# A two-batch attention, state-space and expert kernel: convolution on TensorE, other banks, and another order around the first batch's scans

### What does this kernel compute?

```python
x = x + cross_attention(layernorm(x), ctx_2048, mask)        # 2048 keys per batch, softmax, readout
x = x + ssm(layernorm(x))
x = x + ffn(layernorm(x))                                    # 16 experts, top 6, and a shared one

def ssm(x):                                                  # 512 channels, 16 states, 4 taps
    hidden, gate = split(x @ in_proj_w)
    h = depthwise_conv(hidden, conv_w)[..., :L] + conv_b
    hs = silu(h)
    dt, Bm, Cm = split(hs @ x_proj_w);  Bm, Cm, dt = rms(Bm), rms(Cm), rms(dt)
    dt = softplus(dt @ dt_proj_w + dt_proj_b)
    dA, dBu = exp(dt * -exp(A_log)), dt * hs * Bm
    s_t = dA_t * s_(t-1) + dBu_t;  y_t = sum_n s_t * C_t     # a scan over 128 positions
    return ((y + hs * D_param) * silu(gate)) @ out_proj_w
```

### What was edited?

The convolution's four taps become sixteen matmuls with diagonal matrices (`taps`, built on GpSimd) into PSUM; the first tap on ScalarE and the twelve VectorE operations are gone. The two bias vectors become matmuls of four rows. The banks are dealt out anew: the first batch's spread rows all pass through one bank (`tr_ps`), and the second batch's scores lie in banks 3, 2, 4 of `work` and in `acc_ps`. The orders of the engines' lists change: the second batch's softmax, transposes and readout now stand between the first batch's scans, and the two series of warm-up matmuls at that place are gone.

```diff
+        def sc_ps(b, j):
+            return acc_ps[:, :] if b and j == KB - 1 else work[:, (3, 2, 4)[j] if b else j, :]
+        def ro_ps(b):
+            return work[:, 3, 0:D] if b else tok_ps[:, 0:D]
+        conv_ps = xt_ps
-        bc_ps = [tr_ps, acc_ps]
+        def bc_ps(b, j):
+            return acc_ps if b and j % 2 else tr_ps
...
# GpSimd
+            def make_taps(k):
+                pool.wait_ge(s["half_ready"], 1)
+                lo, hi = CT // 2 * k, CT // 2 * (k + 1)
+                n = TAPS * (hi - lo)
+                g.tensor_tensor(taps[:, lo:hi].rearrange("p c k q -> p (c k) q"),
+                                ident[:, :].unsqueeze(1).to_broadcast([P, n, P]),
+                                half_sb[:, lo:hi, :].rearrange("p c k -> p (c k)").unsqueeze(2).to_broadcast([P, n, P]),
+                                ALU.mult).then_inc(s["taps_ready"], 1)
+            make_taps(0)
+            make_taps(1)
             rsqrt_var(1, 0)
             rsqrt_rms(0)
+            for m in range(4):
+                times_c(m)
             rsqrt_var(1, 1)
-            for m in range(7):
+            for m in range(4, 7):
                 times_c(m)
             rsqrt_rms(1)
...
# ScalarE
-            conv_head(0)
+            hpad_copy(0)
+            conv_tanh(0)
             gate_tanh(0)
-            conv_tanh(0)
             squares(0)
-            softmax_exp(1)
-            pT_copy(1, 2)
-            pT_copy(1, 3)
             softplus_exp(0)
             softplus_ln(0)
-            bc_copy(0, 3)
-            load_exp(0)
+            load_exp()
             decays(0, 0, 0)
-            bc_copy(0, 4)
-            bc_copy(0, 5)
-            decays(0, 0, 1)
             bc_copy(0, 6)
             bc_copy(0, 7)
+            decays(0, 0, 1)
             decays(0, 1, 0)
-            xT_copy(1, 1)
+            softmax_exp(1, 0, 2)
             decays(0, 1, 1)
-            conv_head(1)
-            gate_tanh(1)
+            softmax_exp(1, 2, 4)
+            pT_copy(1, 2)
             decays(0, 2, 0)
+            pT_copy(1, 3)
             decays(0, 2, 1)
             decays(0, 3, 0)
+            xT_copy(1, 1)
+            hpad_copy(1)
             decays(0, 3, 1)
             conv_tanh(1)
+            gate_tanh(1)
             squares(1)
-            bc_copy(1, 0)
             softplus_exp(1)
             yT_copy(0)
-            bc_copy(1, 1)
             softplus_ln(1)
-            bc_copy(1, 2)
-            bc_copy(1, 3)
-            load_exp(1)
+            load_exp()
             decays(1, 0, 0)
+            bc_copy(1, 3)
             bc_copy(1, 5)
...
# VectorE
             bank_max(1, 0)
-            bank_max(1, 1)
-            conv(0)
-            bank_max(1, 2)
-            bank_max(1, 3)
-            row_max(1)
+            silu_h(0)
+            gate_sum(0)
             normed(0)
             bc_high(0)
             dtT_copy(0)
             bc_low(0)
-            pT_copy(1, 0)
             partsT_copy(0)
-            dt_bias(0)
-            pT_copy(1, 1)
+            bank_max(1, 1)
             bc_copy(0, 0)
             bc_copy(0, 1)
             softplus_w(0)
             softplus_rounding(0)
+            softplus_base(0)
             bc_copy(0, 2)
-            softplus_base(0)
             softplus_dt(0, 0)
             softplus_dtu(0, 0)
             inputs(0)
             softplus_dt(0, 1)
             softplus_dtu(0, 1)
-            attn_sums(1)
+            bc_copy(0, 3)
+            bc_copy(0, 4)
+            bc_copy(0, 5)
+            bank_max(1, 2)
             recur(0)
+            bank_max(1, 3)
+            row_max(1)
             inputs(1)
-            residual1(1)
             recur(1)
             inputs(2)
-            norm1(1)
             recur(2)
+            attn_sums(1)
+            pT_copy(1, 0)
             inputs(3)
+            pT_copy(1, 1)
             recur(3)
             inputs(4)
             recur(4)
             inputs(5)
+            residual1(1)
             recur(5)
             inputs(6)
+            norm1(1)
             recur(6)
-            conv(1)
             inputs(7)
             recur(7)
+            silu_h(1)
+            gate_sum(1)
             normed(1)
...
             gated(0)
-            dt_bias(1)
             softplus_w(1)
             softplus_rounding(1)
             softplus_base(1)
-            residual2(0)
             softplus_dt(1, 0)
             softplus_dt(1, 1)
             softplus_dtu(1, 0)
             softplus_dtu(1, 1)
+            bc_copy(1, 0)
+            bc_copy(1, 1)
+            bc_copy(1, 2)
+            residual2(0)
             norm2(0)
             bc_copy(1, 4)
             inputs(8)
             recur(8)
...
# TensorE
+            def conv(b):
+                pe.wait_ge(s["half_ident_ready"], 1)
+                pe.wait_ge(ld_rows, 16)
+                pe.wait_ge(xT_ready, B + b + 1)
+                t_.matmul(conv_ps.rearrange("p (c t) -> p c t", c=CT), rows_sb[:, 0, :], half_rows, start=True, stop=False)
+                pe.wait_ge(s["taps_ready"], 2)
+                pe.wait_ge(s["hpad_ready"], b + 1)
+                for i in range(CT):
+                    for k in range(TAPS):
+                        last = t_.matmul(conv_ps[:, i * T:(i + 1) * T], taps[:, i, k, :], hpad[:, i, k:k + T],
+                                         start=False, stop=(i == CT - 1 and k == TAPS - 1))
+                last.then_inc(s["conv_ready"], 1)
...
             def spread(b, j):
-                if j == 1:
-                    pe.wait_ge(s["z_ready"], b + 1)
-                if j >= 2:
-                    pe.wait_ge(s["bc_odd" if j % 2 else "bc_even"], NBC // 2 * b + j // 2)
+                if j >= 1 + b:
+                    bc_one_copied(pe, b, j - 1 - b)
...
             scores(1, 0)
-            in_proj(0, 0)
+            in_proj(0)
+            gate_proj(0, 0)
+            conv(0)
+            gate_proj(0, 1)
+            dt_bias(0)
+            x_proj(0)
             scores(1, 1)
-            in_proj(0, 1)
+            turn_dt(0)
+            turn_parts(0)
+            dt_proj(0)
+            spread(0, 0)
             scores(1, 2)
+            spread(0, 1)
             scores(1, 3)
-            x_proj(0)
-            ... (transposes, readout and spread of before, two warm_up(4, ...))
-            in_proj(1, 0)
-            in_proj(1, 1)
-            for m in range(7):
-                sum_states(m)
+            for j in range(2, 8):
+                spread(0, j)
+            sum_states(0)
+            sum_states(1)
+            transposes(1, 0)
+            transposes(1, 1)
+            sum_states(2)
+            transposes(1, 2)
+            transposes(1, 3)
+            readout(1, 0, 8)
+            sum_states(3)
+            readout(1, 8, 8)
+            in_proj(1)
+            gate_proj(1, 0)
+            gate_proj(1, 1)
+            conv(1)
+            sum_states(4)
+            dt_bias(1)
             x_proj(1)
+            sum_states(5)
+            sum_states(6)
             turn_dt(1)
             turn_parts(1)
             sum_states(7)
```

More of the change, by code:

```diff
@@ L12, with build @@
 AX = mybir.AxisListType
-def build(nc, x, ctx_t, ctx_n, mask, in_w, chan, x_w, dt_w, out_w, gate_w, w13, w2, out):
+def build(nc, x, ctx_t, ctx_n, mask, in_w, chan, rows, x_w, dt_w, out_w, gate_w, w13, w2, out):
     P = 128
@@ L54, in build, with z_ps, z_tiles @@
         xt_ps, tok_ps = work[:, 4], work[:, 5]
-        ro_ps = tok_ps[:, 0:D]
         in_ps = work[:, 0:2].rearrange("p a k -> p (a k)")
         def y_ps(b, lo, hi):
-            return work[:, 0 if b and lo == CT - 1 else 2, lo * P:hi * P]
+            if not b:
+                return tok_ps[:, lo * P:hi * P]
+            return work[:, 0 if lo == CT - 1 else 2, lo * P:hi * P]
+        def sc_ps(b, j):
[3 more added lines that the diff above has]
+        conv_ps = xt_ps
+        def z_ps(b):
+            return work[:, 2] if b else tok_ps
+        def z_tiles(b):
+            return z_ps(b).rearrange("p (c t) -> p c t", c=CT)
         def yT_ps(b, lo, hi):
@@ L242, in pT_copied, with bc_one_copied @@
             eng.wait_ge(s["pT_dve" if j < KB // 2 else "pT_act"], KB // 2 * b + j % (KB // 2) + 1)
+        BC_ON_ACT = [(6, 7), (3, 5, 6, 7)]
+        BC_ON_DVE = [(0, 1, 2, 3, 4, 5), (0, 1, 2, 4)]
         def bc_copied(eng, b, n):
-            eng.wait_ge(s["bc_even"], NBC // 2 * b + (n + 1) // 2)
-            if n > 1:
-                eng.wait_ge(s["bc_odd"], NBC // 2 * b + n // 2)
+            for name, sets in (("bc_act", BC_ON_ACT), ("bc_dve", BC_ON_DVE)):
+                k = sum(j < n for j in sets[b])
+                if k:
+                    eng.wait_ge(s[name], b * len(sets[0]) + k)
+        def bc_one_copied(eng, b, j):
+            if j in BC_ON_ACT[b]:
+                eng.wait_ge(s["bc_act"], b * len(BC_ON_ACT[0]) + BC_ON_ACT[b].index(j) + 1)
+            else:
+                eng.wait_ge(s["bc_dve"], b * len(BC_ON_DVE[0]) + BC_ON_DVE[b].index(j) + 1)
```

(122 more changed lines are left out.)

177 lines of the change are left out of this document (77 added, 100 removed).

### What did one profiled run look like?

The page is one execution under the profiler, slowest core; times in us unless marked ns, Lnnn a source line. Parts: engine busy times, 40 slices in busy tenths (PEclk is TensorE's granted clock), DMA queues, the critical chain, the costliest instruction groups (busy, mean ns, idle before and its releaser), DMA issues. The chain is left out here.

```text
span 221.6 us, 2739 instructions
## 1 busy us (share of the span) xinstructions
PE 173.9 (78%) x860; PEld 133.4 (60%) x860; DVE 133.4 (60%) x252; ACT 110.4 (50%) x315; POOL 74.9 (34%) x57
## 2 busy tenths in 40 slices
PE   7999979799719916073858646989989978999993
PEld 7538843388607714072735333767777657999982
DVE  3624055679899399805367997476611277665640
ACT  2007005379936990110499913577625553667630
POOL 3000010010076444405020447455461176557620
PEclk9999999999955995555695875899999999999999
DMA  5999999960499000000000000000000000000000
GB/s 152 329 362 387 374 347 354 342 232 4 127 370 343 6 0 3 0 0 0 0 0 0 1 1 0 4 0 0 0 3 0 0 0 24 4 0 0 4 0 24
DMA packets 14704, 21.05 MB, mean 95 GB/s; under 512 B 1153, under 2 KB 9953, under 8 KB 14690
## 3 DMA queue, kind: packets, MB, share of 16 engines
q1 hardware_dynamic: 14690, 20.88, 28.4%
HBM read 20.61 MB, written 0.26 MB: 94 GB/s over the span
## 5 line engine op out<-in xcount | busy, mean ns | idle before, releaser
L822 DVE TENSOR_TENSOR_SCAN st<-dA,work 128x1024 f32<-128x1024 f32 x16 | 36.5, 2284 | 11.8 <-ACT dA L491 11.1
L491 ACT ACTIVATE dA<-dt_sb,negA_sb 128x127 f32<-128x127 f32 x128 | 38.7, 393 | 0.0
L1264 PE MATMUL work<-big,xT_sb 128*128 128x352 f32 x72 | 28.3, 526 | 2.9 <-issue 2.9
L506 ACT ACTIVATE ffn_buf<-work 128x176 f32<-128x176 f32 x36 | 11.4, 316 | 35.3 <-PE work L1264 22.4
L1285 PE MATMUL acc_ps<-big,ffn_buf 128*128 128x256 f32 (+1 forms) x108 | 26.5, 381 | 1.0 <-ACT ffn_buf L541 1.0
L361 POOL TENSOR_TENSOR st<-st,probs 128x1024 f32<-128x1024 f32 x8 | 18.8, 2350 | 22.8 <-DVE work L812 12.5
L361 POOL TENSOR_TENSOR st<-st,bc 128x1024 f32<-128x1024 f32 x8 | 18.8, 2353 | 15.6 <-DVE work L812 14.4
L370 POOL TENSOR_TENSOR w_lo<-big,w_hi 128x704 fp32r<-128x704 f32 x9 | 19.6, 2181 | 10.7 <-ACT w_hi L523 8.5
L340 POOL TENSOR_SCALAR ve<-mv 128x1 f32<-128x1 f32 x6 | 1.8, 293 | 59.7 <-DVE mv L660 59.7
L1285 PEld LDWEIGHTS acc_ps<-big,ffn_buf 128*128 128x128 f32 (+1 forms) x108 | 19.7, 190 | 3.6 <-ACT ffn_buf L541 1.5
L1207 PE MATMUL work<-ident,st 128*128 128x128 f32 x128 | 20.3, 315 | 1.2 <-POOL st L361 1.2
(11 more groups left out here) (148 smaller groups left out, 326.6 us busy)
## 6 DMA issues: line engine op xcount, KB each, us to landing
big<-in_w SPq DMA_DIRECT2D x9, 704.0 KB, 7.8
big<-in_ctx_t SPq DMA_DIRECT2D x8, 512.0 KB, 9.1
big<-in_ctx_n SPq DMA_DIRECT2D x4, 1024.0 KB, 13.1
big<-in_w SPq DMA_DIRECT2D x9, 256.0 KB, 7.7
inw_sb<-in_in_w SPq DMA_DIRECT2D x1, 1024.0 KB, 12.3
big<-in_w SPq DMA_DIRECT2D x9, 96.0 KB, 8.1
outw_sb<-in_out_w SPq DMA_DIRECT2D x1, 512.0 KB, 12.8
xw_sb<-in_x_w SPq DMA_DIRECT2D x1, 320.0 KB, 9.2
```

The source lines that it names most:

```text
L491: last = a.activation(dA[:, m % 4, n, 1:T], dt_sb[:, b, i, 1:T], ACT.Exp, scale=negA_sb[:, i, nn:nn + 1])
L822: v.tensor_tensor_scan(st[:, m % 4].rearrange("p n t -> p (n t)"), dA[:, m % 4].rearrange("p n t -> p (n t)"), in_ps, 0.0, ALU.mult, ALU.a ...
L1264: last = t_.matmul(gu_ps(k)[:, 0:2 * I], xT_sb[:, b, c, :], w13_sb(p)[:, c, e, :], start=(c == 0), stop=(c == KD - 1))
```

### How long did it take before?

| what | value |
|---|---|
| median of three executions | 223.26 us (221.88 to 224.92) |
| the profiled execution, its span | 223.38 us, 221.6 us |
| mean granted TensorE clock | 0.877 |
| busy: PE, DVE, ACT, POOL | 173.9, 133.4, 110.4, 74.9 us |
| granted clock in 40 to 60 us, 60 to 70, 70 to 80, 80 to 90, 90 to 110 | 1.00, 0.59, 0.89, 0.62, 0.50 to 0.52 |
| one input product (L812), one scan (L822), eight decays (L491) | 1.23, 2.29, 2.44 us |
| one product with C (L361), the sum of one half of the states (L1207) | 2.35, 1.04 to 1.91 us |

### What was predicted before the run?

Bound by a chain across engines: first batch to scan 0, its eight scans, second batch's preparation to scan 8. Scan 0 moves 5 us later, scan 8 from 118.3 to about 134 (+16), giving 239 us; range 229 to 249, 8 in 10.

### What happened to the run time?

Change in run time: +7.3%.

The changed kernel takes 240.19 us (median of four executions, 238.63 to 242.38) against 223.46 us (four executions too): ratio 1.0727, 95% interval 1.0622 to 1.0831. Some executions run in a slower state, and each ratio here compares fast executions alone, with the kernel before timed on the same chip, so a ratio is not quite that of the medians. The profiled execution took 238.63 us with a span of 236.5 us, 14.9 us longer than before.

A forecast was written before the change was run, and what follows sets the result against it.

The forecast's parts named there:

- The convolution on TensorE ends about when the tap operations did: First batch's convolution: sixteen tap matmuls, about 4.1 us at full clock, against 5 us of tap operations; end about unchanged.
- Scan 0 comes at 61.4 instead of 56.2 us: First batch up to scan 0: one bank for spread rows, scores between spreads and VectorE copies make it 5 us later.
- The handover of a spread row: First batch before scan 0: each handover in the shared bank costs copy plus spread, 1.3 us.
- ScalarE stands at the third transposed bank until about 82 us, scan 4's decays come at 85: Second batch's attention: ScalarE's copy waits for GpSimd's third product and TensorE's sum until about 82 us; decays at 85.
- Readout ends at 91 to 97 us and VectorE waits for it ahead of scan 5: Second batch's readout, ending at 91 to 97 us, holds VectorE before scan 5; in-projection and convolution come only after.
- Normed rows of the second batch at about 115 us: Second batch's preparation, after in-projection and convolution partly at half clock: normed rows at about 115 instead of 100.6 us.
- From there to scan 8 17.7 us and up to 3 more for the copies, less 0.7 for the bias addition: Normed rows to scan 8: 17.7 us as before, up to 3 added by row copies, 0.7 saved by the bias addition.
- the term for the copies: Before scan 8: three row copies ahead of the first batch's residual lengthen the wait by up to 3 us.
- the forecast 134: Start of scan 8, the second batch's first scan: about 134 instead of 118.3 us, 16 us later.
- The rest of the kernel runs as before: After scan 8: lists stay as they are, so the end moves by what scan 8 loses or gains.
- The strongest way to the other side: Second batch's attention hides wholly between scans at 3.6 us pace; scan 8 near 108, 213 us; any faster result 0.07.

### Why was the prediction right?

The changed kernel took 240.2 us against 223.5, where 239 us had been forecast, with a range of 229 to 249. The mechanism was the forecast one; that the number came within 1.2 us is in part luck, as two errors of the sum stood against each other (below). Scans 0 to 7 are the first batch's state-space scans on VectorE, 8 to 15 the second's.

**The main cause.** The change sets the second batch's softmax, transposes and readout between the first batch's scans, in lists that each engine works off in order. VectorE stood before the row sums and the first transposed bank with scan 3 behind them; on TensorE the third bank's transposes stood behind a state sum (the sum of a scan's result over the states) that waited for GpSimd's product; ScalarE stood 9.6 us before the copy of that bank with the decays of scan 4 behind it; VectorE stood before the second batch's residual with scan 5 behind it; and ScalarE stood 3.6 us before the copy of the convolution's input with the decays of scan 7 behind it. With that attention moved ahead of scan 1 again, and its residual, norm and in-projection with it, the kernel took 227.4 us, 1.013 of before instead of 1.073: some 13 us of the 16.7. With only two state sums moved behind the readout in TensorE's list it took 233.0 us.

**The second cause.** VectorE copies three spread rows (rows of B and C, spread over the partitions for the scans) ahead of the first batch's residual, TensorE's out-projection stands behind two of these copies, and scan 8 behind both. With residual and out-projection ahead of the copies the kernel took 234.9 us, 4.5 us less by the ratios. With both causes undone it took 222.3 against 224.6 us for the kernel before, with the convolution, the bias matmuls and the banks still as changed: the order of the lists was the whole loss.

Point by point:

- *The convolution on TensorE ends about when the tap operations did.* Right: the sixteen diagonal matmuls took 3.84 us, the next projection (x_proj) began at 40.4 instead of 41.5 us, and the convolution alone put on TensorE made the kernel 0.5% slower.
- *Scan 0 comes at 61.4 instead of 56.2 us.* Direction right, size off: it came at 59.1. The stages up to the first batch's normed rows (B, C and dt after their norm) ran 1.1 us earlier than before (43.83 against 44.95 us) where the sum had them unchanged; the other 1.2 us was not traced to a step. The handover of a spread row, summed at 1.3 us, took 1.4. A late scan 0 is also no loss by itself here: with only the convolution moved, scan 0 came 5.0 us late and scan 8 0.1 us late.
- *ScalarE stands at the third transposed bank until about 82 us, scan 4's decays come at 85.* Right mechanism, 1 to 2 us early: the copy began at 80.39 and the decays ended at 83.31 us.
- *Readout ends at 91 to 97 us and VectorE waits for it ahead of scan 5.* Right mechanism; the second half of the readout ran at a granted clock of 1.00 and ended at 89.9, 1 us below the range.
- *Normed rows of the second batch at about 115 us.* They came at 112.5, 2.5 us earlier; the earlier scan 0 and readout point that way, but no run here splits it.
- *From there to scan 8 17.7 us and up to 3 more for the copies, less 0.7 for the bias addition.* It took 21.0 us, 1 us above the sum with the full 3 us; the term for the copies was too small. With residual and out-projection ahead of the copies it took 16.3 us, so that order costs 4.7 us; one part of that is that the out-projection took 1.95 us before and 3.73 in the changed kernel, at a granted clock of 0.50. What else changed there, the bias addition with it, gave back the 1.4 us by which 16.3 is below 17.7. The error of this point offset that of the one before in part, so scan 8 at 133.5 came close to the forecast 134: luck, to that extent.
- *The rest of the kernel runs as before.* Right: scan 8 was 15.2 us late, the end of the span 14.9.

**TensorE's clock** does not carry the loss: the mean granted clock was 0.877 in both kernels, from scan 8 to the end they took 103.0 and 103.3 us, and the kernel with the attention moved ahead, which won back 13 us, had a readout of 9.0 us against 8.2 in the changed kernel.

**The strongest way to the other side** had been that the attention hides wholly between scans at a 3.6 us pace, which would have given 213 us. The shortest distance between scan starts was 3.7 us, but four of seven were 7.7 to 8.4. From 60 to 118 us of the changed kernel TensorE was idle for 20.1 us and VectorE for 22.2, so there was free time that the lists did not let be used. No run here shows an order in which the attention hides wholly. In the kernel before, TensorE was busy for 30.5 of these 58 us, and so not mostly idle there.

The Trainium skill, TensorE: Matmul & The Clock Gate, "Step-by-step: what each phase is for", says that TensorE may pull weight loads ahead, while its matmuls stay in program order. The trace agrees on the order of the matmuls: the third bank's transposes had their data by 70.7 us and began at 79.3, behind a sum whose operand was written at 76.9. With that sum behind the readout, they followed the second bank's at once, and ScalarE's copy of the bank began at 74.0 us instead of 80.4.

### What carries over to other kernels?

Work that is off the critical path is not free to place: in an in-order list, each entry that waits for another engine stops all entries behind it. Before filling a gap, follow for each filler what it waits for, on which engines, and which critical entry stands next in every list that it touches; here one state sum ahead of the third bank's transposes carried a wait for GpSimd through TensorE and ScalarE into VectorE's scans, and GpSimd itself was waiting for a VectorE instruction that stood behind the copy of the first bank. Moving two such sums behind the readout gave 3.0% back. And judge such a change by the distances between the critical instructions' starts, not by busy time: VectorE's and ScalarE's busy time fell by 9.2 us together and TensorE's rose by 9.8 while the kernel became 16.7 us slower, and with the lists reordered the same matmuls cost nothing.

### What did the runs show of the hardware?

A small VectorE cast of 32 columns took 0.18 us in the first batch and 1.82 us in the second, in the same kernel. Timeline after, around 44 and 113 us:

```profile
44.31 0.18 DVE L779 CAST parts<-bcn 128x32 bf16<-128x32 f32 x1
...
112.40 2.34 POOL L407 TENSOR_TENSOR st<-st,bc 128x1024 f32<-128x1024 f32 x1
...
112.95 1.82 DVE L779 CAST parts<-bcn 128x32 bf16<-128x32 f32 x1
```

The slow one ends at 114.77 us, with the GpSimd product that had begun before it (114.74). The kernel before shows the same pair (0.18 and 1.83 us). The Trainium skill, SBUF — State Buffer, "Who interferes with whom", tells of a port pair that VectorE and GpSimd share, held for a whole instruction, the loser waiting; the two rows agree with that, but no run here took the product away to test it.
